# A SwiGLU mixture with the router weights multiplied into the input and the output summed over tiles in TensorE

**Profiler page.** How to read it: one execution, slowest core, us unless ns; L and a number is a source line. 1 busy time by engine, 2 the same in 40 slices (tenths; PEclk the granted TensorE clock), 3 DMA queues, 4 the chain that set the end, 5 groups by cost and what they waited for, 6 DMA issues and landing times. The chain is left out here.

```text
span 6624.6 us, 90355 instructions
## 1 busy us (share of the span) xinstructions
PE 5482.4 (83%) x28459; PEld 3649.7 (55%) x28459; DVE 3342.4 (50%) x4942; ACT 3172.8 (48%) x4668; POOL 2343.2 (35%) x1661
## 2 busy tenths in 40 slices
PE   2454455399999999999999999989544999889999
PEld 1121233277777777777777777733211433378888
DVE  3545431355555555555555555522442444377777
ACT  0333332266666666666666666656202444434443
POOL 6676600345544554454445544400131222200000
PEclk9776777699999999999999999989877999999999
DMA  1111113111111111111111111011002000000000
GB/s 37 33 29 33 34 54 121 49 48 49 52 46 48 46 55 46 48 46 55 47 48 46 53 47 48 20 40 34 24 32 69 20 19 19 28 23 19 10 19 13
DMA packets 201004, 265.78 MB, mean 40 GB/s; under 512 B 79808, under 2 KB 84288, under 8 KB 200160
## 3 DMA queue, kind: packets, MB, share of 16 engines
q1 hardware_dynamic: 181888, 243.72, 12.3%
q0 software_dynamic: 18688, 17.07, 1.4%
HBM read 202.92 MB, written 57.74 MB: 39 GB/s over the span
## 5 line engine op out<-in xcount | busy, mean ns | idle before, releaser
L1385 PE MATMUL attn_logits<-attn_psi_high,attn_fq_high 128*128 128x512 f32 (+1 forms) x3072 | 1322.7, 431 | 64.9 <-POOL attn_psi_low L1100 56.2
L1279 DVE TENSOR_REDUCE attn_nmax<-attn_logits 128x1 f32<-128x512 f32 x1024 | 705.7, 689 | 1283.1 <-PE attn_logits L1385 1267.7
L1100 POOL TENSOR_TENSOR attn_psi_low<-attn_psi,attn_psi_high 128x1536 fp32r<-128x1536 f32 x256 | 894.5, 3494 | 1229.6 <-ACT attn_psi_high L1177 1229.6
L1385 PE MATMUL attn_logits<-attn_psi_high,attn_fq_low 128*128 128x512 f32 (+1 forms) x3072 | 1211.9, 395 | 0.0
L1385 PE MATMUL attn_logits<-attn_psi_low,attn_fq_high 128*128 128x512 f32 (+1 forms) x3072 | 1210.3, 394 | 0.0
L1187 ACT ACTIVATE attn_prob<-attn_logits,attn_nmax 128x512 f32<-128x512 f32 x1024 | 701.9, 685 | 822.6 <-DVE attn_nmax L1279 821.1
L1385 PEld LDWEIGHTS attn_logits<-attn_psi_high,attn_fq_high 128*128 128x128 f32 (+1 forms) x3072 | 578.5, 188 | 328.1 <-issue 125.2
L1265 DVE SCALAR_TENSOR_TENSOR attn_psi<-attn_fk,attn_coef_c,attn_psi 128x512 f32<-128x512 f32 (+1 forms) x768 | 699.9, 939 | 105.3 <-POOL attn_fk L1080 53.9
L1385 PEld LDWEIGHTS attn_logits<-attn_psi_high,attn_fq_low 128*128 128x128 f32 (+1 forms) x3072 | 576.8, 188 | 134.7
L1385 PEld LDWEIGHTS attn_logits<-attn_psi_low,attn_fq_high 128*128 128x128 f32 (+1 forms) x3072 | 583.6, 190 | 107.0 <-issue 15.1
L1336 PE MATMUL attn_turning<-sb_params_attn,attn_prob 128*128 128x128 f32 x4096 | 616.8, 272 | 5.9 <-ACT attn_prob L1187 3.5
(11 more groups left out here) (387 smaller groups left out, 8034.4 us busy)
## 6 DMA issues: line engine op xcount, KB each, us to landing
attn_raw<-qk SPq DMA_DIRECT2D x128, 128.0 KB
attn_raw<-qk SPq DMA_DIRECT2D x128, 112.0 KB
tokens<-qkv_qkv SPq DMA_DIRECT2D x16, 768.0 KB, 3.4
attn_raw<-qk SPq DMA_DIRECT2D x128, 96.0 KB
attn_raw<-qk SPq DMA_DIRECT2D x128, 80.0 KB
token_emb<-hash_tables,token_idx POOLq DMA_INDIRECT x512, 2.5
qk<-qkv_qk SPq DMA_DIRECT2D x16, 512.0 KB
attn_raw<-qk SPq DMA_DIRECT2D x128, 64.0 KB
```

The costliest lines, as they stand in the source:

```text
L1100: nc.gpsimd.tensor_tensor(psi_lo[g % 2][:, :, :], psi[g % 2][:, :, :], psi_hi[g % 2][:, :, :].bitcast(F32), ALU.subtract).then_inc(psi_low ...
L1279: nc.vector.tensor_reduce(nmax[:, g % 2, t:t + 1], L[t][:, :], AX, ALU.max, negate=True).then_inc(maxes.sem, 1)
L1385: last = nc.tensor.matmul(L[t][:, :], a[n % 2][0:w, c, tt], b[g % 2][0:w, c, :], start=c == 0 and b is psi_hi and a is fq_high, stop=c == ...
```

**Old kernel.**

- time, median of 3 runs: 6631.08 us (6626.47 to 6641.41)
- profiled execution: 6626.22 us, span 6624.6 us
- 5808 us to 6624 us of the span, 816 us: PE busy 760.9, PEld 675.3, DVE 595.0, ACT 336.5, POOL 0; granted TensorE clock 0.96
- whole span: PE 5482.4, PEld 3649.7, DVE 3342.4, ACT 3172.8, POOL 2343.2 us

**Reference program.**

```python
def _rmsnorm(v, w):
    return v * jax.lax.rsqrt(jnp.mean(v * v, axis=-1, keepdims=True) + EPS_RMS) * w
...
flat = _rmsnorm(x, ln2_w).reshape(-1, Cx)
probs = jax.nn.softmax(flat @ router_w.T, axis=-1)
tp, ti = jax.lax.top_k(probs, TOPK)                       # TOPK = 2
tp = tp / (jnp.sum(tp, axis=-1, keepdims=True) + 1e-09)
weights = jnp.sum(tp[..., None] * jax.nn.one_hot(ti, NE, dtype=flat.dtype), axis=1)
out = jnp.zeros_like(flat)
for e in range(NE):                                       # NE = 8
    hh = jax.nn.silu(flat @ w1[e].T) * (flat @ w3[e].T)
    out = out + weights[:, e:e + 1] * (hh @ w2[e].T)
return x + out.reshape(Bx, Tx, Cx)
```

**Change tried.**

`swiglu_stage` is written anew. A single stream goes through pairs of sequences in a pipeline of three slots per pair: norm, router and weights of pair n go beside the twelve tiles of pair n - 1 and the end of pair n - 2. The products with w1 and w3 are plain fp32 with the 64 channels of one sequence as rows, one product for each of the two sequences. The router weights are made as before, split in two parts, turned, and spread over the partitions by eight fp32r products with rows of ones; VectorE multiplies each of them with the normed input, and w3 is applied to that weighted input. For the four tiles that two experts share, the two halves of the w3 product are separate matmuls of 64 rows and 64 output columns. w2 is applied with w2 as the stationary operand, and all twelve tiles are summed in one PSUM bank, which gives the output with channels on partitions; x + h is added, and the sum is turned to tokens on partitions. The first and third products have rings of three PSUM banks each; GpSimd makes x + h. `top2` becomes `top2_ranked`, shared with the GELU stage, with the same five steps.

The new lines of the diff, cut to the core; what they replace stands in the kernel above:

```diff
("cs", P, T), ("sum_q", P, P), ("sum_k", P, P), ("sel_sums", P, P), ("one_row", P, 1), ("mask", P, P),
                    ("eps", P, 1)],
         "swiglu": [("avg2", P, P), ("ident", P, P), ("ln", P, 1), ("router", P, 2 * NE), ("w1", P, 12 * P),
-                   ("w3", P, 12 * P), ("w2", P, NE * P), ("w2r", P, NE * D), ("tri", P, NE * NE), ("eps", P, 1)],
+                   ("w3", P, 12 * P), ("w2", P, 12 * D), ("sel_w", P, NE * P), ("tri", P, NE * NE), ("eps", P, 1)],
     }[stage]
     at, out = 0, {}
...
+    SLOT, NT, GROUP, RING, KEPT = 3, NE + NE // 2, NE // 2, 3, 8
+    TICKS, START = 2 * SLOT, 3 * SLOT
+    LOOPS = (PAIRS * SLOT - START) // TICKS
+    LAST = (PAIRS + 1) * SLOT + 2
+    N8 = 2 * TB
...
+        x, h, sq = one("x", [P, T]), one("h", [P, T]), one("sq", [P, T])
+        xn, both = sb("xn", [P, T]), sb("both", [P, T])
+        score, prob, mask, rank = (one(n, [P, N8, NE]) for n in ("score", "prob", "mask", "rank"))
+        small = one("small", [P, 3, N8])
+        ge, gt = one("ge", [P, N8, NE, NE]), one("gt", [P, N8, NE, NE])
+        split = one("split", [P, N8, D])
+        sel = one("sel_weights", [P, NE * P], F32R)
+        wt = one("weights_turned", [P, T], F32R)
+        xe = sb("xe", [P, T], n=NE)
+        gate = sb("gate", [P, T], n=4)
+        hid = sb("hid", [P, 2, T], n=KEPT)
+        z, o = one("z", [P, T]), one("o", [P, TB, 2, D])
+        U1, U3 = ([ctx.enter_context(nc.psum_tensor(f"swiglu_{name}{k}", [P, T], F32)) for k in range(RING)]
+                  for name in ("first", "third"))
+        O = ctx.enter_context(nc.psum_tensor("swiglu_out", [P, T], F32))
...
+        def spread_bank(e):
+            return U1[e % GROUP] if e % GROUP < RING else U3[0 if e < GROUP else 2]
+        def kept(p, k):
+            return hid[(p % 2 * NT + k) % KEPT]
...
+            def root(i, n):
+                nc.scalar.preload_act_table_set("natural_log_exp_and_others")
+                wait(act, ms_ps, i, n)
+                nc.scalar.activation(sq[:, :], A[:, :], ACT.Ln, bias=par("eps")).then_inc(logged.sem, 1)
+                wait(act, logged, i, n)
+                nc.scalar.activation(sq[:, :], sq[:, :], ACT.Exp, scale=-0.5).then_inc(rstd.sem, 1)
+            def shares(i, n):
+                wait(act, shifted, i, n * 2 + 1)
+                wait(act, chain, i, (n - 1) * CHAIN + 2)
+                nc.scalar.activation(prob[:, :, :], score[:, :, :], ACT.Exp).then_inc(exps.sem, 1)
+            def silus(i, p, k):
+                wait(act, up1, i, p * NT + k)
+                for q in range(2):
+                    s = 2 * k + q
+                    wait(act, made, i, p * 2 * NT + s - 4)
+                    nc.scalar.activation(gate[s % 4][:, :], U1[s % RING][:, :], ACT.Silu).then_inc(silu.sem, 1)
+            def turned_back(i, p):
+                wait(act, back, i, p)
...
+                nc.scalar.activation(o[:].rearrange("p t q d -> p (t q d)"), A[:, :], ACT.Copy).then_inc(copied.sem, 1)
...
+...
+            def weighted(i, p, e):
+                wait(dve, spread, i, p * NE + e)
+                wait(dve, up3, i, (p - 1) * NT + NT - 1)
+                tt(xe[e][:, :], spread_bank(e)[:, :], xn[p % 2][:, :], ALU.mult).then_inc(xe_made.sem, 1)
+            def norm(i, n):
+                wait(dve, rstd, i, n)
+                wait(dve, up1, i, (n - 2) * NT + NT - 1)
+                dve.wait_ge(x_in, i * 32 + 16 * (n + 1))
+                tt(xn[n % 2][:, :], x[:, :], sq[:, :], ALU.mult).then_inc(xn_made.sem, 1)
+            def hidden(i, p, k):
+                wait(dve, up3, i, p * NT + k)
+                wait(dve, down, i, p * NT + k - KEPT)
                 for q in range(2):
...
+                done(11)
+                tt(mask[:, :, :], mask[:, :, :], over(small[:, 2, :]), ALU.mult).then_inc(chain.sem, 1)
+                done(12)
+                wait(dve, turned, i, n - 1)
+                nc.vector.tensor_copy(split[:, :, 0:NE].bitcast(F32R), mask[:, :, :]).then_inc(chain.sem, 1)
+                done(13)
+                tt(split[:, :, NE:2 * NE], mask[:, :, :], split[:, :, 0:NE], ALU.subtract).then_inc(chain.sem, 1)
...
+            def weights_copied(i, n):
+                wait(dve, turned, i, n)
+                wait(dve, spread, i, (n - 1) * NE + NE - 1)
+                nc.vector.tensor_copy(wt[:, :], A[:, :]).then_inc(wt_made.sem, 1)
+            def total(i, p):
+                wait(dve, down, i, p * NT + NT - 1)
+                wait(dve, both_made, i, p)
+                wait(dve, back, i, p - 1)
+                tt(z[:, :], O[:, :], both[p % 2][:, :], ALU.add).then_inc(summed.sem, 1)
+            def step(i, g, base):
+                n, r = divmod(g, SLOT)
+                p = n - 1
+                if r == 0 and there(base, p):
+                    for e in range(GROUP):
+                        weighted(i, p, e)
+                if r == 1 and there(base, n):
+                    shift(i, n)
+                if r == 2 and there(base, n):
+                    weights_copied(i, n)
+                if there(base, p):
+                    for k in range(GROUP * r, GROUP * (r + 1)):
+                        hidden(i, p, k)
+                if r == 0 and there(base, p):
+                    for e in range(GROUP, NE):
+                        weighted(i, p, e)
+                if r == 0 and there(base, n):
+                    norm(i, n)
+                if r == 0 and there(base, n - 2):
+                    total(i, n - 2)
+                if r == 1 and there(base, n):
+                    weights(i, n)
+            run(dve, step)
...
+            def firsts(i, p, k):
+                if k == 0:
+                    wait(pe, xn_made, i, p)
+                if k in (0, 1, GROUP):
+                    wait(pe, xe_made, i, p * NE + {0: 1, 1: 2, GROUP: GROUP + 2}[k])
+                wait(pe, silu, i, p * 2 * NT + 2 * k + 1 - RING)
                 for q in range(2):
+                    last = nc.tensor.matmul(U1[(2 * k + q) % RING][:, :], par.cols("w1", k * P, (k + 1) * P, D * q, D * (q + 1)),
+                                            xn[p % 2][D * q:D * (q + 1), :], start=True, stop=True)
+                last.then_inc(up1.sem, 1)
+            def thirds(i, p, k):
+                if k in (0, GROUP):
+                    wait(pe, xe_made, i, p * NE + k + GROUP - 1)
+                wait(pe, made, i, p * 2 * NT + 2 * k + 1 - RING)
+                if k < NE:
+                    for q in range(2):
+                        last = nc.tensor.matmul(U3[(2 * k + q) % RING][:, :], par.cols("w3", k * P, (k + 1) * P, D * q, D * (q + 1)),
+                                                xe[k][D * q:D * (q + 1), :], start=True, stop=True)
+                else:
+                    nc.tensor.sem_inc(passed, 1)
+                    for c in range(2):
+                        for q in range(2):
+                            at = k * P + D * c
+                            last = nc.tensor.matmul(U3[(2 * k + q) % RING][D * c:D * (c + 1), :], par.cols("w3", at, at + D, D * q, D * (q + 1)),
+                                                    xe[2 * (k - NE) + c][D * q:D * (q + 1), :], start=True, stop=True)
+                last.then_inc(up3.sem, 1)
+            def downs(i, p, group):
+                if group == 0:
+                    wait(pe, summed, i, p - 1)
+                for k in range(GROUP * group, GROUP * (group + 1)):
+                    wait(pe, made, i, p * 2 * NT + 2 * k + 1)
+                    for q in range(2):
+                        last = nc.tensor.matmul(O[D * q:D * (q + 1), :], par.cols("w2", k * D, (k + 1) * D), kept(p, k)[:, q, :],
+                                                start=k == 0, stop=k == NT - 1)
+                    last.then_inc(down.sem, 1)
+            def spreads(i, n, first):
+                for e in range(first, first + GROUP):
+                    nc.tensor.matmul(spread_bank(e)[:, :], sel[:, e * P:(e + 1) * P], wt[:, :], start=True, stop=True).then_inc(spread.sem, 1)
+            def step(i, g, base):
+                n, r = divmod(g, SLOT)
+                p = n - 1
+                if r == 0 and there(base, n):
+                    wait(pe, squared, i, n)
+                    wait(pe, wt_made, i, n - 1)
+                    nc.tensor.matmul(A[:, :], par("avg2"), sq[:, :], start=True, stop=True).then_inc(ms_ps.sem, 1)
+                if r == 1 and there(base, n):
+                    wait(pe, xn_made, i, n)
+                    wait(pe, logged, i, n)
                     for t in range(TB):
+                        last = nc.tensor.matmul(A[:, t * 2 * NE:(t + 1) * 2 * NE], xn[n % 2][:, t * P:(t + 1) * P], par("router"),
+                                                start=True, stop=True)
+                    last.then_inc(score_ps.sem, 1)
+                if r == 2 and there(base, n):
+                    wait(pe, chain, i, n * CHAIN + CHAIN - 1)
+                    wait(pe, copied, i, n - 2)
```

(191 more changed lines are left out.)

215 lines of the change are left out of this document (27 added, 188 removed).

**Predicted.** TensorE was taken to bound the mixture stage: 36.7 us of products plus 5 of bubbles, 42 us per pair, sixteen pairs 672, plus 27 filling and draining, against 808; with 5 of splitting, 114 saved: 6517 us, range 6450 to 6585.

**After the run.** The edit saved 1.7% of the run time.

The changed kernel took 6521.1 us, median of 4 runs (6513.1 to 6528.91), against 6629.71 us for the kernel before (4 runs): a ratio of 0.9831, 95% interval 0.9817 to 0.9845. The profiled execution took 6528.91 us, with a span of 6527.3 us, 97.3 us less than the span before.

What follows compares the result with a forecast made beforehand.

Steps and rivals of the forecast that it cites:

- TensorE bounds the stage: Mixture stage: TensorE sets the time, 50.5 us per pair of sequences before, 42 us forecast; VectorE and ScalarE don't bind.
- Main cause: Mixture stage, w2 (down) products: 21.95 us before, to become 12 pairs at 0.87 us per pair of fp32 products.
- The up products: Mixture stage, w1 and w3: 96 products per pair at 0.227 us replaced by 40 fp32 and 16 quarter-array ones.
- The weights at the input: VectorE in the new mixture stage: 24 hidden tiles, some 16 other full tiles, small ones; 30 us per pair, not binding.
- Five us of bubbles per pair: TensorE idle time per pair from three-bank rings and the order of spread, weights and transposes: 5 us added.
- the 36.7 of products in the forecast's sum: TensorE work per pair: 31.3 us product pairs, 1.8 spread, 1.8 transposes, 1.8 router and mean square.
- rings of three banks: PSUM banks that products of one kind use in turn; named as one source of the 5 us of bubbles per pair.
- Filling and draining, 27 us: Start and end of the mixture stage's pipeline: 27 us on top of sixteen pairs at 672 us.
- 5 us of weight splitting gone: Splitting of the weights, no longer needed: 5 us saved besides the stage's 109 us.
- pairs of products at 0.87 us: Mixture stage: two fp32 products, one for each sequence, run together in 0.87 us, taken from the GELU stage.

**Why the prediction held, and which of its terms were off.**

The prediction said 6517 us; measured were 6521.1 us. Point by point:

- **TensorE bounds the stage.** It held. With nothing changed but the w2 products made over the whole array, one after the other, in the new kernel, a pair went from 42.9 to 52.5 us and the kernel from 6521 to 6678 us, slower than the 6630 us of the old one. TensorE's products grew by 10.0 us per pair, and 9.6 of them came through.
- **Main cause.** The gain is the w2 products. Before, the hidden tile was loaded as weights for each block of 128 tokens and w2 was streamed in a layout that for the 128 full rows of an expert was half zeros: 21.95 us per pair. Now w2 with its 64 output columns is loaded, 512 tokens are streamed, and the products of two sequences fill the two halves of the array's columns at once: 10.6 us. That is 11.35 us less of w2 per pair. Side by side is what counts: with the products over the whole array, everything else as in the new kernel, it took 157 us more. The rest of the change costs some 48 us, and 109 us are left. The Trainium skill, page "TensorE: Matmul & The Clock Gate", part "Packing small matmuls — row/col tiling", says that products with few output columns, put at different output partitions, run concurrently. The trace agrees: 16 such instructions took 3.58 us in the new kernel, and 6.87 us when each of them took all the columns.
- **The up products.** The prediction counted them with the rest as a change; they are nearly no gain. 96 fp32r products at 0.227 us were 21.8 us per pair, and 24 pairs of fp32 products over 64 rows at 0.87 us are 20.9 us. An fp32 product over all the columns costs nearly four times an fp32r product (0.86 us, 16 of them in 13.74, against 0.227), but two over half the array run at once and nothing is split, so 48 products do what 96 did.
- **The weights at the input.** The prediction took VectorE to be no limit, and with the weights at the input it is none: 28.3 us busy per pair of 42.7 (30 were predicted). With the new w2 products alone in the old stage, and the outputs still weighed by VectorE, the kernel took 6572 us: 59 us were saved of the 184 that TensorE was expected to get free, since TensorE then stood up to 6.4 us at a time while VectorE made the router weights and weighed a bank, and ran at a granted clock of 0.52 right behind such a wait. So the new stage, with its weights at the input and its new order, lets the w2 gain through; which of the two is needed for it, no run tells. The Trainium skill warns of this ("TensorEngine Tiling (Array Packing)", "PSUM Bottleneck": after tiling, emptying PSUM may become the bottleneck), and this run agrees.
- **Five us of bubbles per pair.** They were 6.2 (42.9 less the 36.7 of products in the forecast's sum), so this term was sized too low, and the pair with it by 0.9 us, 14 us in all. The prediction explained them by rings of three banks, and about 2.5 us of them are that: with SiLU and the hidden product both made over half the tokens, tiles of a single expert came every 1.74 to 1.84 us instead of 1.91 to 2.02, and the kernel took 6482 us. With SiLU alone halved it took 6520 us, no change: the tiles still came every 2.01 us, held by VectorE's hidden product. The ring through ScalarE is not the longer one; how much of the gain needs it shortened too is open, as VectorE's step was not shortened alone. About 1 us is the shared tiles' quarter-array products: made as ordinary ones, beside both halved steps, they gave another 16 us (6466 us), and shared tiles came every 1.82 us instead of 2.08. About 1.2 us is a table load of ScalarE between the router's exponential and SiLU (3.18 us from one first product to the next instead of 1.91), by the timeline only. Some 1.5 us, at the starts of slots, stay unexplained.
- **Filling and draining, 27 us, and 5 us of weight splitting gone.** From the issue of the parameters' load (5790 us) to the end, 737 us less 16 times 42.9 is 51 us; before it was 834 less 808, 26 us. So 25 us more, against 22 predicted. In part this is waiting: at the start TensorE stood 7.05 us for the first router weights, and from 5808 to 5860 us its granted clock was 0.61, against 0.88 in the old stage.

The step that carried the sum, pairs of products at 0.87 us, came from the GELU stage of the same kernel, which already ran in that form. It held: the w2 pairs took 0.88 us, and with the two engine steps halved, a first and a third pair took 1.74 us together at best. The terms that were off, 14 us for bubbles and 3 us for filling, both err on the same side and would have put the forecast at 6534. They account for the two profiled executions, whose spans lie 97.3 us apart, where 114 were forecast. The medians lie 109 us apart, because the profiled execution of the old kernel (6626.22 us) was faster than each of the four in its median, and that of the new one (6528.91 us) the slowest of its four. So that the median came out only 4 us from the forecast is in part luck.

**What to carry to other kernels.**

If a product has only 64 output columns, make the narrow matrix the loaded operand, stream 512 columns, and let two such products write the two halves of a bank: it halved the w2 products here, from 22.0 to 10.6 us. Look first at what empties PSUM behind it: in the old stage, where VectorE made the router weights and weighed every output, two thirds of that gain was lost. In the new one, with the weights at the input and the sum made by TensorE, it came through. When two rings run through two engines, shorten each alone and then both: shortening SiLU alone showed nothing here, as VectorE's ring held the pace, and shortening both gained 40 us.

**What the runs showed of the hardware.**

Four products of 64 rows and 64 output columns, in turn with products of 64 rows and 128 output columns, cost more than two of 128 output columns in their place: 2.08 us per tile against 1.82 us, with SiLU and the hidden product halved and a granted clock of 1.00 in both. The share of the array and the 512 streamed columns are the same.

The kernel before lost time at the start of each round in a way that the sum did not name. TensorE stood 2.84 us for the output of the round, and then its first fp32r products followed each other at 0.43 us instead of 0.23 us, for about 3 us (timeline of the kernel before):

```profile
6113.68 0.76 PE L2712 MATMUL swiglu_ps<-swiglu_xs,swiglu_w_high 128*128 128x512 f32 x1 [2.84 <-DVE swiglu_o L2642]
...
6115.51 0.63 PE L2712 MATMUL swiglu_ps<-swiglu_xs,swiglu_w_high 128*128 128x512 f32 x1
...
6115.94 0.63 PE L2712 MATMUL swiglu_ps<-swiglu_xs,swiglu_w_low 128*128 128x512 f32 x1
```

The granted clock from 6113.68 to 6116.79 us is 0.51, about the lower level of 1.2 GHz. In the new stage TensorE has no wait over 1.2 us between 5992 and 6249 us, and the granted clock of that stretch is 1.00, against 0.98 from 6000 to 6200 us in the old stage and 0.96 over all of it. With the wait of 2.76 us for the hidden product, held up by the load of h, some 4 us per pair were lost that way before: 4.1 us (50.5 less 46.4 of products). The new stage loses 6.2 us, so it doesn't gain by fewer bubbles; it gains although it has 2 us more of them.
